# First row pair through all seven products as x arrives; sigma's row transposed beside the router's logits

### What is the reference?

```python
# x: 8192 tokens x 4096; each core has 1024 tokens. Weights are shared by all cores.
up, gate_pre = x @ up_w.T, x @ gate_w.T                 # 1024 wide
delta = gate_pre - local_point
approx = up @ local_approx_output.T
for m in range(1, 7):                                   # six powers of delta
    t = exp(log|delta| * m - discount[m-1]) * sign(delta)**m * up
    if m > 4: t = t * (|delta| <= 2.5)
    approx += t @ fuse_weight[:, :, m-1].T
ffn = silu(x @ ffn_gate_w.T) * (x @ ffn_up_w.T) @ ffn_down_w.T   # 9984 wide
y = layernorm(x + approx + ffn)
w = top-2 of softmax(y @ W_router.T) over 8 experts, renormalised
base = y @ W_base.T + b_base
lora = einsum(w, y @ lora_A, lora_B) * 2.0              # rank 16 for each expert
out = layernorm(y + base + lora)
```

### What does the change do?

In unit 0, TensorE runs all seven products of a chunk before it goes to the next chunk. The four sum products go to banks of their own (M5 to BR, M6 to BX, M3 to BT, M7 to BY), since they can no longer be stacked on M1 with snapshots in between; VectorE adds the snapshots afterwards ("first s2", "first s3"), and unit 1, whose banks are BX and BY, waits for the third snapshot. In base unit 0, the logits are no longer divided by sigma in their 8x1024 form: sigma's row is transposed by eight one-row transposes beside the logits, its reciprocal is taken as 128x8, and it scales the differences to the largest logit. The correction of the unit's own result is split: the bias part runs behind the lora rows, and the mean part behind the gate operands.

```diff
--- before.py
+++ after.py
@@ -268,6 +268,7 @@
         tc = small[:, 192:256]
         m1 = small[:, 256:264]
         m2 = small[:, 264:272]
+        rs8 = small[:, 280:288]
 
         def bank_p(u):
             return pb[(BP, BX)[u % 2]]
@@ -464,7 +465,24 @@
                 statistics(1, i, [zb[:, q * H:(q + 1) * H] for q in range(4)],
                            [zsq[:, q * H:(q + 1) * H] for q in range(4)])
 
-            for unit in xu:
+
+
+            unit = xu[0]
+            kept = ((BR, 0, T1), (BX, 1, T2), (BT, 3, B22), (BY, 2, T3))
+            for ch in unit["chunks"]:
+                raw_chunk(unit, ch)
+                E.wait_ge(dve, at("dve", ("sum", ch["s"])))
+                for bank, k, pos in kept:
+                    for i, j in enumerate(ch["pairs"]):
+                        mm = E.matmul(pb[bank][:, :], sumt(ch, k, i), op(j, pos),
+                                      start=(j == 0), stop=(j == XP - 1))
+                    if j == XP - 1 and bank != BY:
+                        mm.then_inc(pe, tick("pe", ({BR: "M5", BX: "M6", BT: "M3"}[bank], 0)))
+                mm.then_inc(pe, tick("pe", ("sfree", ch["s"])))
+            n.when["pe", ("M7", 0)] = n.value["pe"]
+            for unit in xu[1:]:
+                if unit["u"] == 1:
+                    E.wait_ge(act, at("act", ("s3", 0)))
                 for ch in unit["chunks"]:
                     raw_chunk(unit, ch)
                 sum_products(unit)
@@ -540,6 +558,10 @@
                     for j in range(8):
                         tr = E.transpose(pb[BZ][:, j * NE:(j + 1) * NE],
                                          lgs[:, j * 128:(j + 1) * 128], ident_s[0:NE, 0:NE])
+                    for j in range(8):
+                        tr = E.transpose(pb[BZ][:, 64 + j:65 + j],
+                                         dsig[0:1, 2 * H + j * 128:2 * H + (j + 1) * 128],
+                                         ident_s[0:1, 0:1])
                     tr.then_inc(pe, tick("pe", "logitsT"))
             mm.then_inc(pe, tick("pe", ("raw", lora[2]["g"])))
             n.when["pe", "loraA"] = n.value["pe"]
@@ -669,6 +691,16 @@
                     own(("c11", u))
                     hidden(unit, Q11, e(4))
                 between()
+                if u == 0:
+
+                    E.wait_ge(act, at("act", ("s2", u)))
+                    E.tensor_tensor(e(5), e(5), e(4), ALU.add).then_inc(
+                        dve, tick("dve", "first s2"))
+                    own("first s2")
+                    E.wait_ge(act, at("act", ("s3", u)))
+                    E.tensor_tensor(e(6), e(6), e(5), ALU.add).then_inc(
+                        dve, tick("dve", "first s3"))
+                    own("first s3")
                 E.wait_ge(act, at("act", ("s2", u)))
                 E.wait_ge(pe, at("pe", ("M5", u)))
                 E.tensor_tensor(e(5), pb[BR][:, :], e(5), ALU.add).then_inc(
@@ -892,18 +924,20 @@
             E.tensor_scalar(nrs[:, 32:34], nrs[:, 32:34], -1.0, None, ALU.mult).then_inc(
                 dve, tick("dve", "nrs"))
 
-            def prepare(unit):
+            def add_bias(unit):
 
                 r, u = unit["idx"], unit["u"]
                 set_ = eset(unit["n"])
-                if unit["n"] > 0:
-                    E.wait_ge(SEM["pload%d" % (unit["n"] % 2)],
-                              at("pload%d" % (unit["n"] % 2), ("p", u)))
                 for row in range(2):
                     E.scalar_tensor_tensor(
                         halves(set_, row), dsig[:, 2 * H:4 * H].rearrange("p (h t) -> p h t", h=2),
                         b_s[:, 2 * r + row:2 * r + row + 1], halves(set_, row), ALU.mult,
                         ALU.add).then_inc(dve, tick("dve", ("bias", u, row)))
+
+            def add_mean(unit):
+
+                r, u = unit["idx"], unit["u"]
+                set_ = eset(unit["n"])
                 for row in range(2):
                     own(("bias", u, row))
                     E.scalar_tensor_tensor(
@@ -911,11 +945,16 @@
                         nrs[:, 2 * r + row:2 * r + row + 1], halves(set_, row), ALU.mult,
                         ALU.add).then_inc(dve, tick("dve", ("prep", u)))
 
+            def prepare(unit):
+
+                E.wait_ge(SEM["pload%d" % (unit["n"] % 2)],
+                          at("pload%d" % (unit["n"] % 2), ("p", unit["u"])))
+                add_bias(unit)
+                add_mean(unit)
+
             def routing(unit=unit):
                 E.wait_ge(SEM["rows_in"], 16)
                 own("nrs")
-                own(("s2", unit["u"]))
-                prepare(unit)
 
                 E.wait_ge(SEM["cstore%d" % (ov[-1]["n"] % 2)],
                           at("cstore%d" % (ov[-1]["n"] % 2), ("c", ov[-1]["u"])))
@@ -924,12 +963,9 @@
                     E.scalar_tensor_tensor(lgs[:, h * H:(h + 1) * H], dsig[0:NE, h * H:(h + 1) * H],
                                            nrs[0:NE, 33:34], pb[bank][0:NE, :], ALU.mult,
                                            ALU.add).then_inc(dve, tick("dve", ("lg", h)))
-                E.reciprocal(hs[0:NE, :], dsig[0:NE, 2 * H:4 * H]).then_inc(
-                    dve, tick("dve", "rsig"))
-                own("rsig")
-                E.tensor_tensor(lgs, lgs, hs[0:NE, :], ALU.mult).then_inc(
-                    dve, tick("dve", "logits"))
+                n.when["dve", "logits"] = n.value["dve"]
                 E.wait_ge(pe, at("pe", "logitsT"))
+                E.reciprocal(rs8, pb[BZ][:, 64:72]).then_inc(dve, tick("dve", "rs8"))
                 E.tensor_copy(lt, pb[BZ][:, 0:64]).then_inc(dve, tick("dve", "lt"))
                 own("lt")
                 l3 = lt.rearrange("p (j k) -> p j k", k=NE)
@@ -949,6 +985,8 @@
                 E.scalar_tensor_tensor(tc, tb, -1e30, ta, ALU.mult, ALU.add).then_inc(
                     dve, tick("dve", "rest"))
                 own("rest")
+                own("rs8")
+                E.tensor_tensor(a3, a3, wide(rs8), ALU.mult).then_inc(dve, tick("dve", "scaled"))
                 E.reduce_max(m2, c3, axis=AX.X).then_inc(dve, tick("dve", "next"))
                 own("next")
                 E.tensor_tensor(c3, c3, wide(m2), ALU.is_equal).then_inc(dve, tick("dve", "second"))
@@ -971,6 +1009,8 @@
                     E.scalar_tensor_tensor(hs[:, h * H:(h + 1) * H], dsig[:, h * H:(h + 1) * H],
                                            nrs[:, 32:33], pb[bank][:, :], ALU.mult,
                                            ALU.add).then_inc(dve, tick("dve", ("hs", h)))
+                own(("s2", unit["u"]))
+                add_bias(unit)
                 E.wait_ge(pe, at("pe", "routeT"))
                 E.tensor_copy(lgs[:, 0:H], pb[BZ][0:NE, :])
                 E.tensor_copy(lgs[:, H:2 * H], pb[BX][0:NE, :]).then_inc(
@@ -1061,7 +1102,8 @@
                 E.wait_ge(pe, at("pe", (prod, u)))
                 if free is not None:
                     E.wait_ge(dve, at("dve", free))
-                E.copy(tile, bank_p(u)[:, :]).then_inc(act, tick("act", (name, u)))
+                bank = pb[{"M1": BP, "M6": BX, "M7": BY}[prod]] if u == 0 else bank_p(u)
+                E.copy(tile, bank[:, :]).then_inc(act, tick("act", (name, u)))
 
             def x_free(prev, events):
 
@@ -1092,6 +1134,8 @@
                             E.activation(halves(delta, row), halves(delta, row), AF.Identity,
                                          bias=lpn_s[:, 2 * pf + row:2 * pf + row + 1]).then_inc(
                                 act, tick("act", ("delta", pf)))
+                if u == 1:
+                    E.wait_ge(dve, at("dve", "first s3"))
                 snapshot(unit, "s1", "M1", e(4), x_free(prev, [("c11", pu), ("v", pf, Q11)]))
                 if kind == "g":
                     E.wait_ge(dve, at("dve", ("c11", u)))
```

### Where does the old version spend its time?

One profiled execution on the slowest core, in us unless ns is written; L12 is line 12 of the kernel. 1 busy time (PEld: TensorE's weight loads), 2 busy tenths in 40 slices (PEclk: granted clock), 3 DMA queues, 4 the chain that ended last, 5 costly groups with the idle time before them and its releaser, 6 DMA issues.

```text
span 4388.8 us, 61674 instructions; the slowest of 8 cores (4377.9 to 4388.8 us)
## 1 busy us (share of the span) xinstructions
PE 4193.2 (96%) x19424; PEld 1880.1 (43%) x19424; DVE 2529.4 (58%) x6067; ACT 457.7 (10%) x725; POOL 587.7 (13%) x1058
## 2 busy tenths in 40 slices
PE   4999999999999999999999999999999999899991
PEld 1444444444444444444344444444444444334440
DVE  4556456655665566545575555455554556756666
ACT  0111011101111111111000000000000011211110
POOL 1111111111111111111111111111111101101114
PEclk7999999999999999999999999999999999999995
DMA  8777778768786778665698887888888878777779
GB/s 145 134 155 155 123 144 161 150 117 150 158 152 115 153 157 154 137 109 87 141 239 200 187 180 168 179 171 186 182 172 175 179 148 181 183 139 164 159 164 277
DMA packets 225419, 705.59 MB, mean 161 GB/s; under 512 B 24612, under 2 KB 26701, under 8 KB 204621
## 3 DMA queue, kind: packets, MB, share of 16 engines
q0 software_dynamic: 147520, 367.00, 54.9%
q1 hardware_dynamic: 74558, 329.14, 22.6%
q10 hardware_dynamic: 3024, 5.51, 0.5%
HBM read 937.41 MB, written 131.08 MB: 243 GB/s over the span
## 4 chain that ended last, share of the span: by engine, by line
PE 91%; DVE 4%; DMA 3%; issue 1%; ACT 0%; POOL 0%; DVEq 0%; another core or an unknown queue 0%; SPq 0%; ACTq 0%; POOLq 0%
PE pb L372 52%; PE pb L333 13%; PE pb L340 13%; PE pb L348 13%; DMA raw<-wstream 1%; DMA ybuf<-et 0%; PE pb L451 0%; DMA ring<-rowbuf 0%; DVE ring L1031 0%; DVE ring L612 0%; DVE ring L615 0%; DMA et<-xq 0%; DVE ring L609 0%; DMA et<-cbuf 0%; DVE ring L1026 0%
## 5 line engine op out<-in xcount | busy, mean ns | idle before, releaser
L372 PE MATMUL pb<-ring,sums 128*128 128x512 bf16 x10816 | 2384.8, 380 | 20.4 <-DVE et L794 19.3
L372 PEld LDWEIGHTS pb<-ring,sums 128*128 128x128 bf16 x10816 | 1057.5, 98 | 1314.2 <-issue 55.2
L1366 POOL DMA_DIRECT2D raw<-wstream x994 | 526.2, 529 | 3717.2 <-DVE et L764 756.8
L333 PE MATMUL pb<-ring,raw 128*128 128x512 bf16 x2704 | 750.1, 381 | 75.4 <-DVE sums L596 47.1
L340 PE MATMUL pb<-ring,raw 128*128 128x512 bf16 x2704 | 750.8, 381 | 0.0
L348 PE MATMUL pb<-ring,raw 128*128 128x512 bf16 x2704 | 750.4, 381 | 0.0
L333 PEld LDWEIGHTS pb<-ring,raw 128*128 128x128 bf16 x2704 | 263.8, 98 | 401.0 <-issue 86.7
L348 PEld LDWEIGHTS pb<-ring,raw 128*128 128x128 bf16 x2704 | 265.8, 98 | 322.9 <-issue 6.7
L340 PEld LDWEIGHTS pb<-ring,raw 128*128 128x128 bf16 x2704 | 265.7, 98 | 322.7 <-issue 6.4
L604 DVE TENSOR_TENSOR sums<-raw,sums 128x384 bf16<-128x384 bf16 (+1 forms) x991 | 337.5, 341 | 105.6 <-DVE sums L601 2.9
L596 DVE TENSOR_TENSOR sums<-raw 128x384 bf16<-128x384 bf16 (+1 forms) x991 | 331.3, 334 | 65.7 <-DMA raw<-wstream 60.7
(11 more groups left out here) (146 smaller groups left out, 1482.1 us busy)
## 6 DMA issues: line engine op xcount, KB each, us to landing
raw<-wstream POOLq DMA_DIRECT2D x724, 384.0 KB, 7.5
ring<-wnat SPq DMA_DIRECT2D x136, 512.0 KB, 8.7
raw<-wstream POOLq DMA_DIRECT2D x269, 256.0 KB, 8.5
cbuf<-et SPq DMA_DIRECT2D x48, 1024.0 KB, 6.4
et<-cbuf SPq DMA_DIRECT2D x48, 1024.0 KB, 11.2
vbuf<-ring SPq DMA_DIRECT2D x62, 512.0 KB, 4.7
ring<-vbuf SPq DMA_DIRECT2D x62, 512.0 KB, 7.1
et<-xq SPq DMA_DIRECT2D x16, 1024.0 KB, 11.5
```

Source lines behind the costliest of these rows:

```text
L333: mm = E.matmul(bank_p(u)[:, :], rawt(ch, 0, i), op(slot_of(unit, j), B11), start=(first and i == 0), stop=(last and i == np_ - 1))
L372: mm = E.matmul(bank[:, :], sumt(ch, k, i), op(slot_of(unit, j), pos), start=(name in ("M5", "M3") and ch is unit["chunks"][0] and i == 0) ...
L1366: E.dma_start(raw[:, c:c + ch["cols"]], ws[ch["off"]:ch["off"] + 128 * ch["cols"]].rearrange("(p c) -> p c", p=128)).then_inc(SEM["land%d" ...
```

### How long did it take before?

| | before |
|---|---|
| measured time, median of 3 | 4392.56 us (4391.5 to 4397.03) |
| profiled execution, its own time | 4390.36 us |
| its span (slowest core, core 1) | 4388.8 us |
| TensorE matmuls busy | 4193.2 us (96%) |
| VectorE busy | 2529.4 us (58%) |
| ScalarE, GpSimd busy | 457.7 us, 587.7 us |
| granted TensorE clock, by core | 0.979 to 0.982 |

### Faster or slower?

The edit hardly moved the run time (-0.3%).

| | before | after |
|---|---|---|
| measured time, median of 10 | 4396.75 us | 4384.61 us |
| ratio, with its 95% interval | | 0.997 (0.9961 to 0.9979) |
| profiled execution, its own time | 4390.36 us | 4385.26 us |
| its span (slowest core) | 4388.8 us (core 1) | 4383.7 us (core 7) |
| mean granted clock of its cores | 0.981 | 0.983 |

The change makes the kernel faster by 0.3%. By the interval that is 13.2 us (9.2 to 17.1); by the two medians it is 12.1 us. The forecast was a gain of 17 us, at the upper end of that interval. The median before, taken over ten executions, is also 4 us above the 4392.56 us of the first three, from which the forecast of 4375 us subtracted.

What follows compares the result with a forecast made beforehand. TensorE was taken to bound the kernel, except where the change acts, where it is starved. Start 12 us plus router 5.3 us net made about 17 us, giving 4375 us, range 4368 to 4383.

Steps and rivals of the forecast that it cites:

- the time gained at the start arrives at the end: Whole kernel: TensorE bounds it elsewhere (busy 96% of the span), so a stall removed reaches the end almost whole.
- Start: Units 0 and 1: 56 of 64 sum products move into earlier gaps; unit 1 begins near 79 us, 12 us gained.
- The end of the first unit's last chunk: Unit 0 after 74.27 us: 14 products, 3.0 us at full clock, 6.0 at half; estimated end 78 us.
- the late rise of the clock as a danger for the second unit: Rival in unit 1: half clock throughout, 112 products take 24 us more, 4399 us; no chance of its own given.
- The arrival of x: Unit 0: the last raw chunk's start was taken from the profile before, at 74.27 us.
- Router: Router and base units: wait and slow stretch go, 9 us; transposes and VectorE delay come back; net 5.3 us.
- the wait for the logits and the half clock behind it: Router: TensorE's 6.63 us wait and 16 products in 6.02 us instead of 3.5 would go, 9 us.
- the price of eight more transposes: Router: eight added transposes would give back 1 us of the gain.
- What comes back behind: Before base unit 1: mean pass (2.47 us) and a wait for late lora rows return as VectorE delay.
- wait for its weights behind the loads of x: Milder rival in unit 1: this wait would halve the first gain, 4381 us; no chance of its own given.

### Why was the prediction right in its direction and too large?

**The main cause of the gain** is the start. Before, 64 sum products of the first unit ran in one block behind the last of x (14.47 us). Now 56 of them run in gaps in which TensorE waited for x anyway. On the mean core the second unit starts at 82.5 us instead of 91.6, 9.1 us earlier; with this part alone the kernel took 4380.3 us against 4390.6 us (medians; the interval of the ratio, 0.9966 to 1.0018, is too wide to decide by itself). That the time gained at the start arrives at the end was foretold, and holds: from the second unit to the router the kernel before takes 3761.2 us on the mean core, the one with the start alone 3761.6, and the changed one 3761.6 in one profile and 3764.6 in the other.

**Start: forecast 12 us, measured 9.1 in the pair of profiles (9.1 to 10.7 over all pairs).** Two terms were mis-sized.

- The end of the first unit's last chunk. The forecast gave 3.0 us for its 14 products at full clock and 6.0 at half, and settled on 78 us, near full clock; with the snapshot that is 4.7 us from the chunk's start at 74.27 to the second unit near 79. TensorE stands still for 4.47 us before the last chunk (core 7), and its groups of two raw products then start 0.80 to 0.86 us apart, that is at half clock; from the chunk's start to the second unit it took 6.28 us on the mean core, 1.6 more than forecast. With the gap filled by 19 extra products it was 4.11 us. So the clock cost 2.2 us, of which the forecast had allowed 0.6. The profile before showed this state already: after a standstill of 5.20 us the same six products ran at half clock, and the granted clock was 0.61 from 77 to 78 us and 1.00 only from there on. The forecast named the late rise of the clock as a danger for the second unit, but charged little of it to the last chunk; in the profile after, the granted clock of core 7 was 0.50 up to 82 us, through nearly the whole chunk. The change could shorten the standstill but not remove it, since VectorE's sums of the last pair of x end it (on six of the eight cores; on the other two the last wait was for the chunk's weights). The Trainium skill, page "TensorE: Matmul & The Clock Gate", section "Wait — 56ns, not 53.3ns?", gives 426.7 ns from start to start for 512 columns at 1.2 GHz and 215.7 ns at 2.4 GHz; the traces here agree (0.43 and 0.216 us).
- The arrival of x. The last chunk started at 74.27 us on the core that the forecast read; on the mean core it was 74.77 us before and 76.24 us after. With the first unit's part alone it was 75.19, with the router's part alone 75.00, and in a second profile of the changed kernel 75.85. Over all full profiles the two with the old start have 74.9 us on the mean and the five with the new one 75.8 (75.19 to 76.24). So about 0.9 us may belong to the change and the rest is spread from execution to execution; no run took that apart. A trace of a cause is that with the old start no core had its last wait before the chunk for the chunk's weights, and with the new one it was so on one or two cores in four of six profiles.

**Router: forecast 8 us up to the late lora products and 5.3 net; measured 5.7 and 3.5.** That the wait for the logits and the half clock behind it (6.02 us for 16 products on core 1, now 3.63) would go was right, and the price of eight more transposes was an upper bound (1 us forecast, 0.56 measured). On the core that the forecast read (core 1), the stretch from the router's first product to the first late lora product fell from 51.1 to 43.1 us, 8.0 us, as foretold. The step that failed here was to take this core's wait of 6.63 us for every core's: over the eight cores it was 4.3 us on the mean, as three cores (0.91, 0.34 and 0 us) had waited 3.6 to 5.1 us for the transfer of an operand just before, in the shadow of the same VectorE work. That wait does not go with the reciprocal; in the profile after, TensorE waited for the transfer on five cores, up to 4.54 us. So the mean core gained 5.7 us. What comes back behind was foretold in kind and size: the mean pass (2.48 us) sits in front of the base unit's first eviction, TensorE waits 1.00 us for it on one core, and to the last statistics it takes 398.0 us instead of 395.7.

The forecast took it for granted that this price had to be paid. It had not: with both passes put back ahead of the logits and the reciprocal still out of the long form, VectorE was done 2.5 us before TensorE came to the transposes, none of them waited, and the stretch to the last statistics was 396.2 us. Taking out the reciprocal over 8x1024 elements (6.53 us) and its multiply (1.21 us) was enough to end the wait for the logits.

**The sum.** 12 and 5.3 us were forecast, together 17. Measured were 13.2 us (9.2 to 17.1) by the ratio and 13.5 us in a repeat. The steps of the profiles, 9.1 and 5.7 less 2.2, give 12.6. The shortfall of the steps against the forecast is 4.7 us: the half clock beyond what the forecast had allowed (1.6 us), the later x (1.5 us in the pair, part of it spread) and the router's wait that only five of eight cores had in full (1.8 us net); the parts are rounded. With the gap filled and the passes put back the kernel took 4375.5 us against 4393.0, 17.5 us less, a gain larger by 4.0 us than the changed kernel's. That this is as much as the forecast sum is a coincidence: the mean pass was in the forecast already, so its 1.8 us are none of the shortfall. The intervals of the two kernels' ratios overlap (0.9927 to 0.9986 and 0.9916 to 0.997), so the 4.0 us rest on medians and on the steps of the profiles, 2.2 and 1.8. Besides, the forecast of 4375 us was subtracted from a median of three executions, 4392.56 us, while ten have 4396.75; that is 4 of the 9.6 us between forecast and result. The parts alone gave 10.3 and 2.4 us by medians, 12.7 in sum, so they add within what executions spread.

**The rivals that were named.** The clock did not stay at half through the second unit: its groups of three raw products are 0.65 us apart from its first product on, 0.216 us each. Nor did it wait for its weights behind the loads of x in the profile after.

**What stays open.** How much the change itself delays x (about 0.9 us by the means, with no cause shown), how much of the wait for the logits moving the passes alone would have ended (an estimate from their lengths is 4.95 of the 6.63 us), and why the stage between, which re-reads partial results, takes 3759.5 to 3764.6 us on the mean core from one profile to the next; this is larger than either of the two costs found.

### What carries over to other kernels?

A block of work that can be moved into gaps of a slow load is worth its length, less the part behind the last piece; that part must be priced at the clock which the gap before it leaves, and a standstill that the change does not remove (here 5.20 us before, 4.47 after) leaves the same low clock behind it. Before passes are moved out of the way of a wait, read when their results are needed: here, with the one long instruction gone, the passes fitted under TensorE's work, and behind it they stood in front of an eviction. A gain of a few tenths of a per cent should be read from milestones averaged over all cores, and more than one profile of the same kernel is needed before a difference of 3 us in an untouched stage is explained.

### What did the runs show of the hardware?

- TensorE's clock: after a standstill of 1.35 us it was still full (two raw products 0.43 us, at 69.39 us of the changed kernel), after 4.47 us it was at half. Products whose result nobody reads held it at full, and with a rest of 0.26 us before the chunk its 14 products ran in 3.2 us.
- VectorE's reciprocal over 8x1024 float32 took 6.53 us, a multiply of two such operands 1.21 us, 5.4 times less. The Trainium skill, page "VectorE: DVE Perf Modes", section "First, the fixed hardware budget", says that the reciprocal is an iterated division in the pipeline, with a repeat count of 8; no run here shows the repetition; what the rows show is the price. With the same 1024 values spread over 128 partitions (128x8) it took 0.21 us.
- In the profile after, the cores' spans go from 4370.6 to 4383.7 us: cores that run the same program on the same amount of data differ by 13.1 us, as much as the whole change brings.
